# Making x_j and x_i group by group inside the last normalization of a four-layer graph network

**Profile.** How to read it: one execution, slowest core, us unless ns; L and a number is a source line. 1 busy time by engine, 2 the same in 40 slices (tenths; PEclk the granted TensorE clock), 3 DMA queues, 4 the chain that set the end, 5 groups by cost and what they waited for, 6 DMA issues and landing times. The chain is left out here.

```text
span 3550.6 us, 38396 instructions
## 1 busy us (share of the span) xinstructions
PE 2441.5 (69%) x11894; PEld 1985.6 (56%) x11894; DVE 2255.3 (64%) x4233; ACT 1359.8 (38%) x2765; POOL 1761.7 (50%) x1293
## 2 busy tenths in 40 slices
PE   4668734555555536775019987249999999965998
PEld 3522214555555524654019954248988988853788
DVE  4979946888888878886015443225465555617788
ACT  2268834545554510000004344023433444323776
POOL 0257887777777778888877677720000000033000
PEclk9778865555555557888559998679999999966999
DMA  9993235666666676775247731156645545331355
GB/s 373 354 356 30 27 27 153 194 179 189 190 190 185 194 160 166 188 192 107 0 72 192 180 39 1 1 123 171 187 123 171 174 142 173 109 87 26 110 173 176
DMA packets 339432, 521.98 MB, mean 147 GB/s; under 512 B 144969, under 2 KB 226690, under 8 KB 332194
## 3 DMA queue, kind: packets, MB, share of 16 engines
q1 hardware_dynamic: 190100, 437.58, 38.8%
q0 software_dynamic: 135920, 61.61, 15.5%
q10 hardware_dynamic: 13214, 20.35, 1.7%
HBM read 370.82 MB, written 148.58 MB: 146 GB/s over the span
## 5 line engine op out<-in xcount | busy, mean ns | idle before, releaser
L1092 PE MATMUL banks<-rows_r,lhs_r 128*128 128x448 f32 x3500 | 897.4, 371 | 319.2 <-issue 189.2
L1092 PEld LDWEIGHTS banks<-rows_r,lhs_r 128*128 128x128 f32 x3500 | 666.2, 190 | 388.5 <-issue 309.3
L692 POOL DMA_INDIRECT counts<-wts x391 | 629.9, 1611 | 308.1 <-issue 142.3
L701 POOL DMA_INDIRECT weights<-wts x391 | 635.2, 1625 | 200.0 <-issue 198.2
L525 DVE SCALAR_TENSOR_TENSOR ring_r<-ring,dinv,rows_r 128x896 fp32r<-128x896 f32 (+1 forms) x300 | 303.4, 1033 | 414.0 <-ACT rows_r L513 414.0
L1092 PE MATMUL banks<-ring_r,lhs_r 128*128 128x448 f32 x1750 | 524.3, 370 | 0.0
L1180 PE MATMUL banks<-lhs_r,oT 128*128 x440 | 216.5, 492 | 406.9 <-DVE reg L1549 270.7
L709 POOL DMA_INDIRECT reg<-tab_p,w x440 | 427.6, 972 | 134.1 <-issue 124.9
L513 ACT ACTIVATE rows_r<-ring,dinv 128x896 fp32r<-128x896 f32 (+1 forms) x300 | 284.5, 951 | 489.0 <-PE banks L1092 340.1
L757 POOL DMA_INDIRECT el<-tab_l,base_i x25 | 24.0, 959 | 811.4 <-DMA tab_l<-reg 804.0
L1180 PEld LDWEIGHTS banks<-lhs_r,oT 128*128 128x128 f32 x440 | 138.4, 315 | 432.4 <-issue 432.3
(11 more groups left out here) (253 smaller groups left out, 3755.0 us busy)
## 6 DMA issues: line engine op xcount, KB each, us to landing
ring<-weights SPq DMA_DIRECT2D x225, 448.0 KB, 3.4
ring<-counts SPq DMA_DIRECT2D x150, 448.0 KB, 3.4
zbuf<-reg SPq DMA_DIRECT2D x220, 256.0 KB, 3.2
reg<-zbuf SPq DMA_DIRECT2D x55, 1024.0 KB, 4.9
counts<-ring SPq DMA_DIRECT2D x25, 1568.0 KB, 16.4
weights<-ring SPq DMA_DIRECT2D x25, 1568.0 KB, 17.8
ring<-weights SPq DMA_DIRECT2D x75, 224.0 KB, 3.3
dr<-low_rows_d SPq DMA_DIRECT2D x55, 256.0 KB, 5.6
```

The costliest lines, as they stand in the source:

```text
L692: pool.indirect_dma_start(counts, bass.IndirectOffsetOnAxis(ap=ix_c[:, k:k + 1], axis=0), vals_c[:, k:k + 1], None, compute_op=ALU.add).th ...
L701: pool.indirect_dma_start(weights, bass.IndirectOffsetOnAxis(ap=ix_w[:, k:k + 1], axis=0), vals_w[:, k:k + 1], None, compute_op=ALU.add).t ...
L1092: m = pe.matmul(bank[:, 0:BLK], lhs[part], rows[:, c:c + BLK], start=first, stop=last)
```

**Old kernel.**

| what | us |
|---|---|
| median of 3 runs | 3556.95 |
| lowest and highest run | 3551.42, 3560.07 |
| profiled execution, its time | 3552.57 |
| profiled execution, its span | 3550.6 |
| busy in the span: TensorE, VectorE, ScalarE, GpSimd | 2441.5, 2255.3, 1359.8, 1761.7 |
| all x + g on GpSimd, one instruction | 13.7 |

**Computes.**

```python
# layer 3 (GAT): one attention weight per head, heads mixed, added to x
alpha = softmax(leaky_relu(alpha_l + alpha_r, 0.01), axis=1)
tmp = einsum('nh,nhd->nd', alpha[:n], xt[col[:n]])
x = x + broadcast(tmp)
h = maximum(layernorm(x), 0)
# layer 4, on x0 = h
x0_i = leaky(x0 @ W1 + b1)            # leaky: slope 0.2
x0_j = leaky(x0 @ W2 + b2)
a1 = x0_i @ wa1 + ba1[0]
a2 = x0_j @ wa2 + ba2[0]
att = sigmoid(a1[row] + a2[col])
out = segment_sum(att[:, None] * x0_j[col], row) + x0
x = x + out
```

**Modification.** In the last layer the plan of PSUM banks, TensorE, ScalarE and VectorE go group by group: transposes of four tiles, two pairs of x_j, one block of x_i for each half. ScalarE copies a group's transposes as soon as its tiles are normed, then its x_i. VectorE handles x_j and x_i of part q - 2 after the statistics of step q. GpSimd adds the normed features to x in five parts. The heads are mixed in place in the gathered rows, the gathered table has 260 columns instead of 264, and several buffers have other places. Two of the five low splits are made inside the aggregation, and the last high split behind the first sigmoid.

```diff
@@ psum_plan
-    add("gT3", tg, "A")
-    add("xj", pairs, "V")
-    add("xi", [(j, b) for j in range(JH) for b in range(NB)], "A")
+    for g in range(-(-NT // 4)):
+        add("gT3", [(j, g) for j in range(JH)], "A")
+        add("xj", [(k,) for k in (2 * g, 2 * g + 1) if k < NPAIR], "V")
+        add("xi", [(j, g) for j in range(JH)], "A")
@@ gpsimd
-            pool.wait_ge(ln_out, 4 * NT)
-            pool.tensor_tensor(x_nat, x_nat, g_nat, ALU.add).then_inc(x_plus, 1)
+            for s in range(NSPLIT):
+                ts = slice(s * LG, (s + 1) * LG)
+                pool.wait_ge(ln_out, 3 * NT + (s + 1) * LG)
+                pool.tensor_tensor(x_nat[:, ts, :], x_nat[:, ts, :], g_nat[:, ts, :], ALU.add).then_inc(x_plus, 1)
@@ scalar, layernorm
-                        copy_groups(q * LG // 4)
+                        copy_groups((q + 1 if stage == "gT3" else q) * LG // 4)
...
+                        if stage == "gT3":
+                            copy_node_i(g)
+                            if g in (NSPLIT - 1, NSPLIT):
+                                high_j(g - NSPLIT + 1)
...
+            def copy_node_i(b):
+                for j in range(JH):
+                    bank = empty_bank(act, number["xi", (j, b)])
+                    emptied(act.activation(xiT[:, j, b * BLK:(b + 1) * BLK], bank[:, 0:BLK], ACT.Identity,
+                                           bias=vec[:, V0["ab1"] + j:V0["ab1"] + j + 1]))
+
+            def high_j(s):
+                act.wait_ge(x_plus, s + 1)
+                high_step(4, s)
@@ scalar, last layer
             layernorm(3, exponentials, "gT3", gT)
-            act.wait_ge(x_plus, 1)
-            for s in range(NSPLIT):
-                high_step(4, s)
...
+            for s in range(2, NSPLIT - 1):
+                high_j(s)
...
             for u in range(AHEAD):
                 sigmoid(u)
+            high_j(NSPLIT - 1)
@@ tensor
-            to_T("gT3", g_nat, ln_out, 3 * NT)
-            pe.wait_ge(drained_a, nth[number["gT3", (JH - 1, 6)]])
-            node_rows("xj", gT, w32)
-            node_cols("xi", w31, gT, JH, JH)
+            for g in range(-(-NT // 4)):
+                to_T_group("gT3", g, g_nat, ln_out, 3 * NT)
+                pe.wait_ge(drained_a, nth[number["gT3", (JH - 1, g)]])
+                node_rows("xj", gT, w32, pairs=range(2 * g, min(NPAIR, 2 * g + 2)))
+                node_cols("xi", w31, gT, JH, JH, of=(g,))
             for b in range(NB):
                 bank = open_bank(number["a1", (b,)])
                 for k in range(JH):
-                    pe.wait_ge(xi_ready, k * NB + b + 1)
+                    pe.wait_ge(xi_ready, JH * b + k + 1)
@@ vector, layernorm
                     if q:
                         scales(q - 1)
+                    if q >= 2:
+                        behind(q - 2)
                 scales(NT // LG - 1)
+                behind(NT // LG - 2)
+                behind(NT // LG - 1)
@@ vector, last layer
-            layernorm(3, mix_heads)
...
-                if s:
-                    low_step(4, s - 1)
-            low_step(4, NSPLIT - 1)
...
+            def nodes(s):
+
+                node_j(s)
+                node_i(s)
+                if s == NSPLIT - 2:
+                    low_step(4, 0)
...
+            layernorm(3, mix_heads, nodes)
+            low_step(4, 1)
+            low_step(4, 2)
@@ vector, aggregation
+                if u in (2 * LG, 4 * LG):
+                    low_step(4, 2 + u // (2 * LG))
```

More of the change, by code:

```diff
@@ L60 @@
 XW = H + 2 * HEADS
+XE = H + HEADS
 GROUPS = ((0, 4), (4, 3))
@@ L202, in gnn_kernel @@
         low_rows_d = nc.dram_tensor("low_rows_d", (KS, P), BF16).ap()
-        tab_x = nc.dram_tensor("tab_x", (NP, XW), F32).ap()
+        tab_x = nc.dram_tensor("tab_x", (NP, XE), F32).ap()
         tab_l = nc.dram_tensor("tab_l", (NP, HEADS), F32).ap()
@@ L297, in gnn_kernel @@
         uT, h2T, h3T = view(RD, JH, NP), view(RE, 2 * JH, NP), view(RD, JH, NP)
-        lhs_at = ((RB, RE), (RB, RC), (RB, RC), (RB, RC), (RB, RE))
+        lhs_at = ((RB, RE), (RB, RC), (RB, RC), (RB, RC), (RB, RF))
         DR = (NB - 1) * BLK
         rows_at = (tuple(RF + DR + k * UW for k in range(ROWS)),) * 4 + (
-            (RF + LD, RF + LD + UW, RD + ROWS * UW, RD + (ROWS + 1) * UW),)
-        assert DR + ROWS * UW <= W_ and LD + 2 * UW <= W_ and (ROWS + 2) * UW <= W_
+            tuple(RD + LD + (ROWS + k) * UW for k in range(ROWS)),)
+        assert DR + ROWS * UW <= W_ and LD + 2 * ROWS * UW <= 2 * W_
         supT, x0T, dinv_row = view(RD, JH, NP), view(RE, JH, NP), view(RF, DR)
         gT2 = view(RF, JH, NP)
[L309 to L313, removed]
+        xt_nat, xt_edge = view(RD, NT, XW), view(RD, NT, XE)
+        xiT, xj_nat, a1row = view(RD + NT * XE, JH, LD), view(RF, NT, H), view(RD, LD)
+        assert NT * XE + JH * LD <= 2 * W_
+        att = [view(RD + LD + k * UW, UW) for k in range(ROWS)]
         outT = view(RC, JH, NP)
@@ L648, in _ @@
             sp.wait_ge(drained_a, nth[number["lg", (-(-NT // 4) - 1,)]])
-            sp.dma_start(tab_l.rearrange("(t p) c -> p t c", p=P), xt_nat[:, :, H:H + HEADS]).then_inc(l_stored, 16)
+            sp.dma_start(tab_l.rearrange("(t p) c -> p t c", p=P), xt_nat[:, :, XE:XW]).then_inc(l_stored, 16)
             for s in range(NSPLIT):
@@ L652, in _ @@
                 sp.dma_start(tab_x[s * LG * P:(s + 1) * LG * P].rearrange("(t p) c -> p t c", p=P),
-                             xt_nat[:, s * LG:(s + 1) * LG, :]).then_inc(xt_stored, 16)
+                             xt_nat[:, s * LG:(s + 1) * LG, 0:XE]).then_inc(xt_stored, 16)
             sp.wait_ge(filled, number["h3", (JH - 1, NB - 1)] + 1)
@@ L1002, in open_bank, with to_T_group @@
                 return ps[bank_of[g]]
+            def to_T_group(stage, gi, src_nat, done, base):
+                for j in range(JH):
+                    bank = open_bank(number[stage, (j, gi)])
+                    ts = tiles_of((gi,), 4)
+                    for t in ts:
+                        if done is not None:
+                            pe.wait_ge(done, base + t + 1)
+                        m = pe.transpose(bank[:, (t - ts[0]) * P:(t - ts[0] + 1) * P],
+                                         src_nat[:, t, j * P:(j + 1) * P], ident[:, :])
+                    m.then_inc(filled, 1)
             def to_T(stage, src_nat, done, base, behind=None):
                 for gi in range(-(-NT // 4)):
[L1007 to L1015, removed]
+                    to_T_group(stage, gi, src_nat, done, base)
                     if behind and gi:
@@ L1019, in to_T, with node_rows @@
                     behind(gi)
-            def node_rows(stage, lhs, rhs, width=H, per=2, nk=JH, base=0, block_ready=None):
-                for gi in range(-(-NT // per)):
+            def node_rows(stage, lhs, rhs, width=H, per=2, nk=JH, base=0, block_ready=None, pairs=range(NPAIR)):
+                for gi in pairs:
                     bank = open_bank(number[stage, (gi,)])
@@ L1039, in wait_block, with node_cols @@
                         pe.wait_ge(drained_v, nth[number[name, (b0, JH - 1, b)]])
-            def node_cols(stage, w, rhs, nj, nk, ready=None, block_ready=None):
+            def node_cols(stage, w, rhs, nj, nk, ready=None, block_ready=None, of=range(NB)):
                 for j in range(nj):
-                    for b in range(NB):
+                    for b in of:
                         bank = open_bank(number[stage, (j, b)])
@@ L1300, in after, with layernorm @@
                 v.wait_ge(drained_v, nth[g])
-            def layernorm(k, ready=lambda q: None):
+            def layernorm(k, ready=lambda q: None, behind=lambda q: None):
                 def scales(q):
@@ L1680, in _ @@
                 do(v.tensor_tensor(attn_tmp[:, 0, :], gatw[:, j, 0:H], attn[:, side, :], ALU.mult))
-                v.tensor_reduce(gatw[:, j, H + side * HEADS:H + (side + 1) * HEADS],
+                v.tensor_reduce(gatw[:, j, XW - (side + 1) * HEADS:XW - side * HEADS],
                                 attn_tmp[:, 0, :].rearrange("p (h d) -> p h d", h=HEADS), AX_X, ALU.add).then_inc(gat_w_ready, 1)
@@ L1772, in logits @@
                 v.wait_ge(edge_x[q], 16 * LG)
-                do(v.tensor_tensor(al[:, ts, :], el[:, ts, :], xt_edge[:, ts, H + HEADS:XW], ALU.add))
+                do(v.tensor_tensor(al[:, ts, :], el[:, ts, :], xt_edge[:, ts, H:XE], ALU.add))
                 do(v.scalar_tensor_tensor(al[:, ts, :], al[:, ts, :], 0.01, al[:, ts, :], ALU.mult, ALU.max))
@@ L1788, in mix_heads, with node_j @@
                 for hd in range(HEADS):
-                    last = v.tensor_tensor(mix[:, ts, hd * OC:(hd + 1) * OC], xt_edge[:, ts, hd * OC:(hd + 1) * OC],
+                    last = v.tensor_tensor(xt_edge[:, ts, hd * OC:(hd + 1) * OC], xt_edge[:, ts, hd * OC:(hd + 1) * OC],
                                            al[:, ts, hd:hd + 1].to_broadcast([P, LG, OC]), ALU.mult)
                 do(last)
```

(31 more changed lines are left out.)

**Forecast.** The prediction took a chain through TensorE, ending in attention row a1 before the last aggregation, to set the kernel's end. Near 40 us of new waits against 16 removed gave plus 19 us: 3576 us, between 3560 and 3591.

**Outcome.** Run time went up by 0.65%.

| | before | after |
|---|---|---|
| median of 10 runs, us | 3552.78 | 3575.57 |
| lowest and highest, us | 3544.01, 3560.07 | 3571.24, 3582.88 |
| span of the profiled execution, us | 3550.6 | 3570.6 |

The ratio is 1.0065, with a 95% interval of 1.0053 to 1.0077: the change made the kernel slower by about 23 us. The busy time of VectorE and ScalarE is hardly touched (2255.3 us in both kernels, 1359.8 and 1360.4), so what came there is waiting.

A forecast was written before the change was run, and what follows sets the result against it.

The forecast's parts named there:

- What is removed: Last layer, VectorE around x_j: 16 us of waits removed; with work moved under the normalization, 20 to 25 us freed on paper.
- The other wait named there: Ahead of x_j: ScalarE's first split waits on the one large GpSimd add, idling VectorE 12.81 us; the change removes this.
- VectorE's new waits: Inside the normalization: VectorE waits for pairs needing next-step tiles; 14 us first part, 6 to 7 next two, near 40 altogether.
- ScalarE stays with a group until its x_i is there: Last layer's groups: ScalarE is held 13 to 14 us per group before taking the square root and norming the next tiles.
- Bursts at the low clock: TensorE in the groups: 10 us bursts with gaps, each starting at low clock; 5.6 us for two x_j pairs.
- a1 in one block behind the last x_i: Attention row before the last aggregation: still one block of 10.7 us, ending near 3328 instead of 3310.
- One more split before the first rows: Between a1 and the last aggregation's first rows: the split of part five adds 1.3 us.
- The pass behind it unchanged: The pass after a1, bound by TensorE, keeps its time.
- The sum: Whole kernel: a1 ends near 3328 instead of 3310 and the pass behind is unchanged, plus 19 us, 3576 us in all.

**Why the prediction was right.**

The change made the kernel 23 us slower (3552.8 to 3575.6 us). The main cause is VectorE's place in the new order. It takes x_j of one part (five tiles of nodes) in the middle of the normalization, but one pair of that part belongs to tiles that ScalarE norms only after the scales given just before, so VectorE waits for ScalarE, the transposes, the copies and TensorE, and the next statistics wait for VectorE. Its waits for x_j grew from 15.2 to 41.9 us. The stretch from VectorE's second addition of logits, just ahead of the mixed heads, to the first matmul of the last aggregation took 118.9 us before and 139.4 after. With nothing changed but VectorE's parts put one step later, it fell to 124.4 us and the kernel from 3575.6 to 3560.1 us.

- **What is removed.** I forecast that 16 us of VectorE's waits for x_j would go. The kernel before had 15.2 of them, and with x_i made behind all groups and VectorE one step later 0.6 were left, so they can go; as changed, the new waits stand in their place. The other wait named there, of ScalarE's first split on the one large addition of GpSimd, was read not quite right: in the profile this wait (12.0 us) ended with VectorE's first long step on x_j. That step took 3.53 us in place of 1.49 beside the addition, so the addition cost about 2 us there.
- **VectorE's new waits.** I worked out 14 us in the first part, 6 to 7 in the second and third, about 12 over the last two, near 40 in all. Measured: 12.3, 6.8, 8.3, and 14.5 over the last two, 41.9 in all. The reason and the total held; the later parts were forecast 1 to 3 us too short. In the first part a held addition of heads (2.6 us, below) stood where VectorE would else have waited, so 14 us were right for the two together (14.9).
- **ScalarE stays with a group until its x_i is there, 13 to 14 us a group.** From the first normed tile to the last copy of x_i it was 14.4, 14.0, 13.4 and 13.2 us in the first four groups, and ScalarE waited 55.5 us for x_i in all. The prediction counted this stay and VectorE's place as one chain and gave neither a price of its own. The runs do: with x_i made behind all groups the stretch fell by 8.5 us (139.4 to 130.9), and VectorE one step later brought 14 to 15 us with x_i in either place.
- **Bursts at the low clock.** I forecast that TensorE would start each burst at the low clock. Five of the seven began at 0.50 granted clock, 1.2 GHz, behind idle times of 2.46 us and more; the burst from 3285.8 us ran at 1.00, 2.4 GHz, and the last, behind 2.00 us, at 0.74 in its first 1.4 us and 0.50 in the next 2.1. In the five, TensorE took 5.9 to 6.7 us for two pairs of x_j, against 3.72 us at 1.00; I had reckoned 5.6. With matmuls of no use in the gaps the stretch fell by 7.5 us; the time of the kernel, 3573.7 against 3575.6 us, does not show it. By the Trainium skill, page "TensorE: Matmul & The Clock Gate", section "What's actually happening", the default state of the clock is throttled and activity releases it; the rows agree. These 7.5 us are not on top of the other terms: VectorE's waits for x_j fell by 7.0 us in the same run, from 41.9 to 34.9.
- **a1 in one block behind the last x_i.** It took 10.69 us before and after. I forecast its end 18 us later; counted from the start of the stretch it came 19.5 us later (112.5 and 132.0 us).
- **One more split before the first rows, 1.3 us.** From the end of a1 to the first matmul it took 6.36 us before and 7.35 after, 1.0 more. This held.
- **The pass behind it unchanged.** 234.0 us before, 237.2 after in the two profiles, and 234.1 to 236.3 in the six other kernels with the changed aggregation. Unchanged within the scatter.
- **The sum.** Plus 19 us forecast; plus 20.5 in the stretch and 22.8 between the medians of ten runs. The forecast waits alone, 40 against 16, would make plus 24, and the prediction does not say what brings that down to 18. The traces do: VectorE's last statistics came 34.3 us later in the stretch (two waits of 19.1 us together, 12.6 us of work moved ahead of these statistics, 2.6 us of a held addition), and from there to a1 it took 14.8 us less (59.0 and 44.3). That the forecast of 3576 us met the measured 3575.6 so closely is luck: the three runs of the kernel before that it started from stood 4.2 us above the ten, and the change cost 3.8 us more than forecast.
- **The step that was missing.** I let the addition in five parts count only as a wait removed. Each part can meet VectorE on the heads and hold one instruction for 2.6 us. In the changed kernel this struck once, at 3214.55 (3.39 us for 0.82), where ScalarE's stay with the first group was longer anyway. With the old order put back and the rest of the change kept it struck three times and cost 7.6 us of the stretch: 123.5 us with five additions, 115.9 with one.

So the mechanism and the size were right. The prediction did not price the two waits apart, missed that two bursts did not start at the low clock, and left out one cost that this order hides.

**What to carry to other kernels.**

Work pushed into the gaps of an in-order engine must be ready when the engine gets there: ask for each piece which step its last input comes from, and if it is the step just started, place the piece one step later. One step was worth 15 us here, more than the 12.8 us of idle time that the gap offered. And ask what is left to win: with both waits mended the stretch was 116.9 us, against 115.9 us with the old order, the smaller parts of the change and one addition. When work is cut in parts so that it can start early, look at what runs beside each part as well as at what waited for the whole. And where a kernel's total scatters by 10 us and more, measure the touched stretch between two fixed events in every trace as well: the 15 us show in the medians too, the 3 to 9 us of the smaller steps are read from one profiled execution of each kernel, and in two of the comparisons the medians moved by about 6 us more or less than the stretch.

**What the runs showed of the hardware.**

A VectorE addition of 128x640 that reads two operands from SBUF took 0.82 us alone and 3.39 us when it started beside a GpSimd addition of 3.0 us; it ended 0.7 us after GpSimd did. A VectorE addition of 128x512 that reads one operand from PSUM and one from SBUF kept its 0.69 us in the middle of a GpSimd addition of 13.7 us.

TensorE's clock stayed at 0.50 through 14.6 us of transposes and matmuls of 8 columns in which TensorE was busy all the time (kernel before, 3126.8 to 3141.4), and through the first 3.6 us of the matmuls of 256 columns behind them; from 3145 to 3150 it was 0.96.
